# A gated cross-attention and FFN block: shorter warm-up, other order of the first row copies, smaller pick loads, paced loads

### What is the reference?

```python
x = x + tanh(g_xattn[0]) * xattn(layernorm(x), ctx, ctx)     # x, ctx: (16, 512, 512)
x = x + tanh(g_ffn[0])   * ffn(layernorm(x), w1, b1, w2, b2) # hidden width 2048
# xattn: 16 heads of 32; key m is seen by query n only if |n - m| <= 128; softmax; times ctx
# ffn:   relu(x w1^T + b1) rounded to 4 exponent and 3 mantissa bits, times w2 rounded the same way,
#        plus b2; the sum is rounded to 5 exponent and 10 mantissa bits
```

### What was edited?

TensorE runs 11 warm-up matmuls instead of 24, and three matmuls on the identity stand between the first transposes. The picks are loaded into 8 rows of each key block instead of 32; VectorE and GpSimd write the zeros of all 32 rows before. The first loads change their order, and those behind x of block 1 wait for scores. ScalarE lays out the third 32 rows of the keys in slots 1 and 4 and not ahead of slot 0. The queries of block 1 are prepared one slot later, the keys of block 2 two slots earlier.

```diff
-Q_LATER = {1: 11, 2: 8}
+Q_LATER = {1: 12, 2: 8}
+K_LATER = {2: -2}
+THIRD_AT = {0: 1, 1: 4}
-WARM_UP = 24
+WARM_UP = 11
+BETWEEN = {(0, 0): 0, (0, 4): 1, (1, 0): 0, (1, 4): 2}
-W1_AT, W1_STEP = 12, 4
+W1_AT, W1_STEP, W1_AHEAD = 12, 4, 7
+LOADS_AT = (1, 10, 14, 18)
 # key_due
-    return [n for n in range(K_DIRECT, blocks) if t == at + HEADS * n]
+    return [n for n in range(K_DIRECT, blocks) if t == at + HEADS * n + K_LATER.get(n, 0)]
 # SyncE; load_x(n), load_ctx(n) issue the load of one block
-            sp.dma_start(x1_of(0), x_rows[0]).then_inc(x_landed[0], 16)
-            sp.dma_start(ctx_of(0), ctx_rows[0]).then_inc(ctx_landed[0], 16)
-            for n in range(1, BLK):
-                sp.dma_start(ctx_of(n), ctx_rows[n]).then_inc(ctx_landed[n], 16)
-                if n == 1:
-                    sp.wait_ge(ctx_landed[n], 16)
-                sp.dma_start(x1_of(n), x_rows[n]).then_inc(x_landed[n], 16)
-                if n == 1:
-                    for kb in range(2):
-                        sp.dma_start(keys[ROWS:P, kb, :, :], picks).then_inc(picks_landed[kb], 16)
-                elif n == 2:
-                    for kb in range(2, BLK):
-                        sp.dma_start(keys[ROWS:P, kb, :, :], picks).then_inc(picks_landed[kb], 16)
-            ... (gates, b1, b2)
+            def load_picks(kb):
+                sp.wait_ge(picks_cleared, kb + 1)
+                sp.dma_start(keys[ROWS:ROWS + 2 * GRP, kb, :, :], picks).then_inc(picks_landed[kb], 16)
+            load_x(0)
+            load_ctx(0)
+            load_ctx(1)
+            sp.wait_ge(ctx_landed[0], 16)
+            load_x(1)
+            load_ctx(2)
+            load_picks(0)
+            load_picks(1)
             for t in CLOCK:
+                if t in LOADS_AT:
+                    sp.wait_ge(scores_done, t + 1)
+                # LOADS_AT[0]: picks 2 and 3, x 2; [1]: ctx 3; [2]: x 3; [3]: gates, b1, b2
...
-                    if t == max(0, W1_AT + W1_STEP * (f - W1_STAGES) + 2):
-                        if f >= W1_STAGES:
+                    if t == W1_AT + W1_STEP * f - W1_AHEAD:
+                        if f < W1_STAGES:
+                            sp.wait_ge(scores_done, t + 1)
+                        else:
                             sp.wait_ge(w1_lo_done, 2 * (f - W1_STAGES + 1))
 # GpSimd, behind its constants and ahead of rstd of block 0
+            pool.wait_ge(nmax_ready, 1)
+            for kb in range(2, BLK):
+                pool.wait_ge(picks_cleared, kb)
+                nc.gpsimd.memset(keys[ROWS:P, kb, :, :].rearrange("p h t -> p (h t)").bitcast(F32), 0.0).then_inc(picks_cleared, 1)
+            pool.wait_ge(picks_cleared, BLK)
 # ScalarE
-            for n in range(K_DIRECT):
-                ... (third rows of keys n, ahead of slot 0)
             for t in CLOCK:
+                for n in range(K_DIRECT):
+                    if t == THIRD_AT[n]:
+                        ... (the same copy, second half of the heads)
-                if t == 12:
+                if t == 24:
                     act.wait_ge(small_in, 64)
 # VectorE, ahead of its first wait
+            for kb in range(2):
+                nc.vector.memset(keys[ROWS:P, kb, :, :].rearrange("p h t -> p (h t)").bitcast(F32), 0.0).then_inc(picks_cleared, 1)
-                if t == 14:
+                if t == 26:
                     dve.wait_ge(small_in, 64)
 # TensorE, behind the transposes of (n, pairs)
+                for _ in range(BETWEEN[n, pairs.start]):
+                    nc.tensor.matmul(s_bank[1][:], ident16[:], ident16[:].unsqueeze(1).broadcast_to([P, 4, P]),
+                                     start=True, stop=True)
 # host
-    picks = np.zeros((P - ROWS, HEADS, P), np.float16)
+    picks = np.zeros((2 * GRP, HEADS, P), np.float16)
```

More of the change, by code:

```diff
@@ L232, in flamingo_block @@
         ones_ready, nmax_ready = sem("ones_ready"), sem("nmax_ready")
+        picks_cleared = sem("picks_cleared")
         picks_landed = [sem(f"picks_landed{i}") for i in range(BLK)]
@@ L374, in _, with load_x, load_ctx @@
         def _(sp):
-            sp.dma_start(x1_of(0), x_rows[0]).then_inc(x_landed[0], 16)
-            sp.dma_start(ctx_of(0), ctx_rows[0]).then_inc(ctx_landed[0], 16)
-            for n in range(1, BLK):
+            def load_x(n):
+                sp.dma_start(x1_of(n), x_rows[n]).then_inc(x_landed[n], 16)
+            def load_ctx(n):
                 sp.dma_start(ctx_of(n), ctx_rows[n]).then_inc(ctx_landed[n], 16)
-                if n == 1:
-                    sp.wait_ge(ctx_landed[n], 16)
-                sp.dma_start(x1_of(n), x_rows[n]).then_inc(x_landed[n], 16)
-                if n == 1:
-                    for kb in range(2):
-                        sp.dma_start(keys[ROWS:P, kb, :, :], picks).then_inc(picks_landed[kb], 16)
-                elif n == 2:
-                    for kb in range(2, BLK):
-                        sp.dma_start(keys[ROWS:P, kb, :, :], picks).then_inc(picks_landed[kb], 16)
@@ L389, in _ @@
[L389 to L392, removed]
-            for t in CLOCK:
+            def load_picks(kb):
+                sp.wait_ge(picks_cleared, kb + 1)
+                sp.dma_start(keys[ROWS:ROWS + 2 * GRP, kb, :, :], picks).then_inc(picks_landed[kb], 16)
@@ new lines, in _ @@
+            load_x(0)
[6 more added lines that the diff above has]
+            load_picks(1)
+            for t in CLOCK:
+                if t in LOADS_AT:
+                    sp.wait_ge(scores_done, t + 1)
+                if t == LOADS_AT[0]:
+                    load_picks(2)
+                    load_picks(3)
+                    load_x(2)
+                if t == LOADS_AT[1]:
+                    load_ctx(3)
+                if t == LOADS_AT[2]:
+                    load_x(3)
+                if t == LOADS_AT[3]:
+                    for i, gate in enumerate((g_xattn, g_ffn)):
+                        sp.dma_start(gates[:, i:i + 1], gate.rearrange("(a n) -> a n", a=1).broadcast_to([P, 1])).then_inc(small_in, 16)
+                    sp.dma_start(b1_sb[:], b1t).then_inc(small_in, 16)
+                    sp.dma_start(norm2[:, 1, :], b2.rearrange("(a n) -> a n", a=1).broadcast_to([P, D])).then_inc(small_in, 16)
@@ L555, in _ @@
                                  ACT.Copy).then_inc(q_rows[0], 16)
-            for n in range(K_DIRECT):
[L557 to L560, removed]
-            for t in CLOCK:
+            for t in CLOCK:
+                for n in range(K_DIRECT):
+                    if t == THIRD_AT[n]:
+                        act.wait_ge(k_even, n + 1)
+                        act.wait_ge(k_odd, n + 1)
+                        nc.scalar.activation(both(keys[2 * DH:3 * DH, n], SECOND), both(keys[DH:2 * DH, n], SECOND),
+                                             ACT.Copy).then_inc(k_rows[n], 16)
                 for s in range(HALVES):
```

### What does the profiler show before the change?

How to read it: one execution, slowest core, us unless ns; L and a number is a source line. 1 busy time by engine, 2 the same in 40 slices (tenths; PEclk the granted TensorE clock), 3 DMA queues, 4 the chain that set the end, 5 groups by cost and what they waited for, 6 DMA issues and landing times.

```text
span 240.8 us, 6764 instructions; the slowest of 8 cores (238.4 to 240.8 us)
## 1 busy us (share of the span) xinstructions
PE 227.5 (94%) x2592; PEld 168.6 (70%) x2592; DVE 148.3 (62%) x463; ACT 156.8 (65%) x428; POOL 89.5 (37%) x143
## 2 busy tenths in 40 slices
PE   6948999999979999999999999999999999999995
PEld 6815445655648888787558888875788886588863
DVE  2495867779767658686998695569756502800004
ACT  3483887568778777987777889888678632033310
POOL 6321578567757855592512222223222110000000
PEclk9995999999997999999999999999999999999999
DMA  6685576733754662246014200000110000110002
GB/s 131 137 196 182 143 188 194 193 118 122 208 150 131 200 200 90 87 119 189 4 44 110 68 4 3 0 3 0 46 48 0 4 0 3 44 44 3 0 3 87
DMA packets 12336, 21.03 MB, mean 87 GB/s; under 512 B 2256, under 2 KB 2512, under 8 KB 12304
## 3 DMA queue, kind: packets, MB, share of 16 engines
q1 hardware_dynamic: 12304, 20.60, 30.6%
HBM read 13.38 MB, written 2.10 MB: 64 GB/s over the span
## 4 chain that ended last, share of the span: by engine, by line
PE 83%; DVE 6%; ACT 5%; issue 3%; POOL 1%; POOLq 0%; DVEq 0%; ACTq 0%
PE f_bank L918 33%; PE o_bank L965 9%; PE f_bank L937 9%; PE t_bank L1021 9%; PE s_bank L1063 6%; PE f_bank L989 3%; PE m_bank L873 3%; PE m_bank L897 3%; PE f_bank L1029 2%; PE f_bank L982 2%; ACT probs_t L598 1%; DVE masked L771 1%; PE t_bank L982 1%; PE s_bank L1048 1%; DVE stats L814 1%
## 5 line engine op out<-in xcount | busy, mean ns | idle before, releaser
L771 DVE CUSTOM_DVE_ANT_0 masked<-s_bank,mask 128x256 f32<-128x256 f32 (+1 forms) x128 | 61.8, 488 | 25.4 <-PE s_bank L1063 23.1
L598 ACT ACTIVATE probs_t<-t_bank 128x256 f32<-128x256 f32 (+1 forms) x128 | 55.0, 435 | 9.1 <-PE t_bank L1021 8.6
L488 POOL TENSOR_SCALAR_AFFINE_SELECT probs_t<-probs_t 128x512 f32<-128x512 f32 x48 | 31.0, 662 | 64.5 <-ACT probs_t L598 64.2
L568 ACT ACTIVATE hq<-f_bank,b_sb 128x256 fp8e4<-128x256 f32 x64 | 30.3, 474 | 36.9 <-PE f_bank L918 36.8
L609 ACT ACTIVATE masked<-masked,nbias 128x256 f32<-128x256 f32 (+1 forms) x80 | 44.2, 553 | 0.2 <-DVE nbias L771 0.2
L1063 PE MATMUL s_bank<-keys,queries 96*128 96x256 f16 (+1 forms) x128 | 39.4, 308 | 4.0 <-DVE nmax L771 2.0
L1021 PE MATMUL t_bank<-queries,keys 128*128 128x128 f16 x320 | 39.9, 224 | 2.5 <-ACT queries L602 1.6
L918 PE MATMUL f_bank<-xt_hi,w_hi 128*128 128x256 f16 x256 | 38.4, 272 | 0.1
L918 PE MATMUL f_bank<-xt_lo,w_hi 128*128 128x256 f16 x256 | 38.4, 272 | 0.0
L918 PE MATMUL f_bank<-xt_hi,w_lo 128*128 128x256 f16 x256 | 38.4, 272 | 0.0
L1021 PEld LDWEIGHTS t_bank<-queries,keys 128*128 128x128 f16 x320 | 24.0, 99 | 18.5 <-issue 7.3
(11 more groups left out here) (111 smaller groups left out, 302.0 us busy)
## 6 DMA issues: line engine op xcount, KB each, us to landing
w_raw<-in_L_ffn_w SPq DMA_DIRECT2D x16, 256.0 KB, 3.3
y<-in_L_ffn_w SPq DMA_DIRECT2D x16, 256.0 KB, 2.9
x<-in_x SPq DMA_DIRECT2D x8, 256.0 KB, 4.3
ctx_sb<-in_ctx SPq DMA_DIRECT2D x8, 256.0 KB, 4.6
queries<-packed_q SPq DMA_DIRECT2D x14, 128.0 KB, 2.5
out_y<-y SPq DMA_DIRECT2D x7, 256.0 KB, 2.0
keys<-packed_k SPq DMA_DIRECT2D x12, 128.0 KB, 2.6
queries<-packed_q SPq DMA_DIRECT2D x14, 64.0 KB, 2.3
```

Source lines behind the costliest of these rows:

```text
L488: nc.gpsimd.affine_select(out=corner, in_=corner, compare_op=ALU.is_ge, fill=0.0, base=0, pattern=[[0, GRP], [-1 if before else 1, P]], ch ...
L568: nc.scalar.activation(hq[:, f, s % 2, :], f_bank[(f + 1) % 2][:, 0:HALF * P], ACT.Relu, bias=b1_sb[:, f:f + 1], saturate=False).then_inc( ...
L598: nc.scalar.activation(probs_t[:, u % PROBS, h % GRP, 0:width * P], tile[:, 0:width * P], ACT.Exp, scale=SCALE).then_inc(expt_done, 1)
L771: nc.vector.tensor_tensor_reduce(masked[:, m % 3, 0:width * P], tile[:, 0:width * P], mask[:, col:col + width * P], scale, BIG, ALU.add, A ...
```

### How fast was the old version?

| | before |
|---|---|
| time, median of 3 runs | 242.32 us (241.9 to 261.51) |
| the profiled execution's own time | 242.55 us |
| its span, slowest core (core 4) | 240.8 us |
| spans of the 8 cores | 238.4 to 240.8 us |
| mean granted TensorE clock, die 0 / die 1 | 0.998 / 0.989 |
| busy: TensorE, VectorE, ScalarE, GpSimd | 227.5, 148.3, 156.8, 89.5 us |
| chain that ended last | TensorE 83%, VectorE 6%, ScalarE 5%, issue 3% |

### Did it help?

New time over old: 1.0191, so slower.

| | before | after |
|---|---|---|
| time, median | 243.38 us (4 runs) | 247.25 us (4 runs, 245.88 to 247.76) |
| ratio to before | | 1.0191, 95% interval 1.0151 to 1.0232 |
| the profiled execution's own time | 242.55 us | 247.66 us |
| its span, slowest core | 240.8 us (core 4) | 245.8 us (core 2) |
| spans of the 8 cores | 238.4 to 240.8 us | 238.9 to 245.8 us |

The kernel became 1.9% slower. No engine has notably more to do, TensorE even 2.2 us less; the time is idle time. The page of after, core 2, in 40 slices of 6.1 us, shows where: TensorE has digits of 4 and 5 in the fifth and seventh slice (24.6 to 30.7 and 36.9 to 43.0 us), VectorE a 1 in the fifth, and the clock dips in the fifth and sixth.

The account below looks back on a forecast made before the run. The prediction took the warm-up, then the data, to bound the start and TensorE the kernel from about 40 us; 1.8 + 0.6 + 0.2 = 2.6 us won made 242.3 into 239.7 us, range 237.0 to 241.8.

Parts of the forecast that it names:

- TensorE bounds the kernel from about 40 us on: From about 40 us TensorE is busy 117.4 of the last 118 us, so time won at the start arrives nearly whole.
- The paced loads hardly matter: From about 40 us on, loads paced behind TensorE were said to hardly matter; the sum has no term for them.
- The start wins 1.8 us: Before the first scores: shorter warm-up, then data set the start; first transposes at about 8.1, first scores 13.07 to about 11.3.
- ScalarE's wait for ctx of block 2 goes, 0.6 us: Behind the first scores: ScalarE's wait until 14.36 goes through lighter picks and earlier load; only 0.6 us counted, VectorE nearly full.
- The clock gives back 0.2 us: Granted clock 0.51 from 20 to 24 us: denser start may shorten this, new gap may lengthen it; 0.2 us counted.
- The sum, 239.7 us: Whole kernel: 1.8 + 0.6 + 0.2 = 2.6 us won, so 242.3 becomes 239.7 us.
- The way to the other side: Half clock before first scores, some 12 us, matmuls twice as long: costs 5 us, ends at 245; slower by over 2% 0.04.

### Why was the prediction wrong?

The main cause: the change ties SyncE's loads to the scores (the pacing), and this alone costs more than all the rest of the change wins. With the pacing taken back and everything else kept, the kernel took 239.42 us, 0.9867 of before (0.9822 to 0.9912); the full change took 247.25 us, 1.0191; the pacing alone, put into the kernel before, took 250.96 us, 1.0344 (1.0293 to 1.0396). So the pacing costs 7.8 us in the changed kernel and 8.0 in the one before.

The mechanism: SyncE issues in one order the loads and the transfers that lay out the packed keys and queries of later blocks. A slot is one step of the list that every engine walks, one head of a block, 16 to a block. While SyncE waits for scores (6.5 us at its first paced loads), the DMA engines are little used: 0.24 busy from 8 to 20 us, where they were 0.86 busy before. The loads that were in flight then come after 20 us, onto the queue on which SyncE also has to issue the packed keys and queries. Four such transfers take it 2.4 to 2.6 us to issue, one 256 KB load 0.5 us. In the profiled run the queries of block 1 were packed at 19.17 us and began to go out at 21.29; TensorE idled 3.8 us until 27.74, and the granted clock was 0.50 (1.2 GHz) from 28 to 32 us, having been 1.00 up to 24. Then ScalarE, which serves its work in order, stood 3.9 us in slot 24 for the b2 load, which SyncE holds back until the scores of slot 18; one semaphore counts the gates, b1 and b2, so the tanh of the gates waits for b2 too. From the residual add of block 0 on every kernel took 192.4 to 193.0 us, so all that was lost ahead of it reached the end.

The loss can be placed slot by slot against the kernel with the pacing taken back, as TensorE keeps the same times in both up to slot 15. The first score of block 1 comes 2.5 us later. Slots 16 to 20 take 6.1 us and not 3.6, at half clock: a filler matmul of 512 columns takes 0.63 us there and not 0.38. Slots 24 to 28 take 8.9 us and not 4.6, with ScalarE's wait for b2 and a second stretch of lower clock behind it (0.63 from 44 to 48 us). Together that is 9.3 us, where the two spans differ by 9.0. Against the kernel before, the late queries only used up a lead that had grown to 5.3 us by slot 15; the changed kernel was still 1.3 us ahead at slot 16, and 5.1 us behind at slot 28.

By the Trainium skill, "TensorE: Matmul & The Clock Gate", Part 1, the array's clock is throttled unless activity releases it; the trace agrees, with 0.50 behind the idle 3.8 us of core 2. Core 1 idled 2.3 us at the same place and kept 1.00 through 32 us.

Point by point:

- *TensorE bounds the kernel from about 40 us on, so the microseconds of the start arrive at the end.* Right from the residual add of block 0 on, which starts at 48.2 us in the kernel before and 53.3 in the changed one: losses ahead of it arrived whole too. The 117.4 of 118 us only cover the time from 120 us on, and with the pacing TensorE was still short of work behind 40 us, 35.09 of 40 us busy up to 80 us where it was 38.09 before.
- *The paced loads hardly matter.* This step failed. The term for it in the sum was nothing; measured, it is the 7.8 us above. The prediction looked at the loads only from 40 us on and never asked what stands behind them in SyncE's order at 20 us. In the kernel before, the DMA engines were 0.86 busy from 8 to 20 us; moving that work later has to land somewhere, and it landed where packed keys, queries, w1 pieces and b2 have dates.
- *The start wins 1.8 us: first transposes at about 8.1, first scores at about 11.3 instead of 13.07.* Nearly right in mechanism; measured 8.33 and 11.72, so 1.35 us against that core. The two clears on GpSimd took 1.95 us and rstd, the reciprocal root, started at 5.82, near the estimate (2.0 and 5.7). The shorter warm-up ended at 6.82 us and not at 6.0 to 6.5, its 22 passes taking 4.45 us, 0.20 each and not 0.16; the data came later still, so this cost nothing. One VectorE copy took 0.68 us and not 0.42.
- *ScalarE's wait for ctx of block 2 goes, 0.6 us.* It did: that split started at 11.81 without a wait, where it was 14.36. The packed queries were done at 19.17 us and not at 21.87, so 2.7 us were won by there, slowest core against slowest core, more than the 1.8 + 0.6 of the sum.
- *The clock gives back 0.2 us.* With the pacing this was wrong: half clock from 28 to 32 us. Without it the mean clock is 0.993 to 1.000 on all cores, and the spread of the cores fell from 2.4 to 0.8 us.
- *The sum, 239.7 us.* Without its pacing the change makes 239.42 us, but that the two numbers meet is in part luck: beside it the kernel before took 242.97 us and not 242.3, so 3.6 us were won where the sum has 2.6. The error of 7.5 us on the full change is that of the one step, which costs 7.8.
- *The way to the other side was half clock after the shorter warm-up, from before the first scores on, at 5 us.* It didn't come: the clock was 1.00 up to 24 us on all cores, and with 24 warm-ups again the kernel took 249.8 us. The time did end on that side, by another road: the lower clock came later, behind the waits for loads, and a matmul of 512 columns then took 1.7 times as long, not twice.

The study's own first theory also failed in part: it named two late transfers, b2 and the queries of block 1. Awaiting b2 later (247.81 us), issuing the queries ahead of two 256 KB loads (247.17) or both (247.33) won nothing clear of the noise, since the next late load took over, in one case one that the mending itself had put later.

How the pacing delays a transfer can be read in part. SyncE began the last of the four queries transfers of block 1 at 23.3 us, against 22.0 with the pacing taken back, and the four took 3.1 to 4.3 us to land, against 2.4 to 3.4. So at this wait both the later issue (1.3 us) and the longer way to landing (by up to 0.9 us) count. For b2 only the date of issue counts: it took 8.3 us to land in the changed kernel and 8.9 with the pacing taken back, but went out at 32.29 us and not at 10.2.

What stays open: which of the paced loads matters most, as they weren't tried one by one, and what the later issue and the longer landing each cost for the w1 pieces.

### What carries over to other kernels?

Before loads are made to wait, look at the queue that issues them: what is behind them there, when is it due, and is the stretch they leave busy or idle? The DMA time left idle early in this kernel was not made up later, and a paced load delays every later transfer in its issuer's order, the small urgent ones too. Small doesn't mean quick to land either, as the b1 and b2 loads below show. When removing one wait wins nothing, look at what ended last instead, and suspect a common cause ahead of all of them; a run that takes the whole suspected part away settles more than runs that mend its symptoms.

### What did the runs show of the hardware that wasn't expected?

Issuing is not cheap beside the transfers: four transfers of 64 and 128 KB took SyncE 2.44 us, some 0.6 us each, while one landed in about 2.3 us. The Trainium skill, "DMA: Bandwidth & Descriptors", section "Issuing engines are not separate DMA queues", says that issuing from more engines only saves the time to initiate a DMA, usually small relative to the DMA itself; here it was a quarter of it, and one engine issued them all.

The loads of the two biases were slow to land. b1, 8 KB, took 6.3 to 7.1 us from issue to landing, and b2, one row written to all 128 partitions (256 KB), 7.4 to 9.0 us, in the kernel before, the changed one and those with the pacing taken back or alone. The 256 KB loads of x, ctx and w1 had medians of 3.3 to 4.6 us in the kernels before and after, though the one of x issued right behind b2 in the changed kernel took 9.0. Issued at 12.3 us and awaited in slot 12, b2 landed at 19.7 in the kernel before; released by the scores of slot 18 and awaited in slot 24, it landed at 40.6 in the changed one.

Heavy DMA traffic beside the compute of 8 to 20 us cost TensorE nothing: 8.99 us busy and 77 matmuls in that window at a DMA share of 0.24 (the changed kernel) as at 0.73 (the pacing taken back).
